# Fused patch tokenizer and transformer layer: the tokenizer's weight splits, window sums, biases and tail in another order

## What was changed

The weights are loaded from the tenth convolution tile on, all of them, the integer ones into the upper half of the kv tile instead of the finished patches. Each load has a semaphore. The high part of w_qkv is written by ScalarE after convolution tile 13, the integer weights are scaled by VectorE after the statistics of tile 16, their high parts are written by ScalarE ahead of the queries, and the low parts by GpSimd ahead of the query products; the kv copies of tiles 9 and on wait for those. Means and aggregates become additions of halves. The second mean and the second normalisation are spread over the kv tiles. The biases of the local projection and of the class token are added on VectorE instead of by one-row matmuls. In the tail, the second probabilities come ahead of the first aggregate, the local outputs are transposed after both global products, the patch products come after the transposes of the global scores, and the exponential ahead of the patch copies.

```diff
@@ -107,12 +107,7 @@
-        ints = patches[:].rearrange("p k n -> p (k n)").bitcast(I32)
-        gu_int = ints[:, 0:CK * 2 * HID].rearrange("p (k n) -> p k n", k=CK)
-        gu_float = gu_int.bitcast(F32)
-        d_int = ints[:, CK * 2 * HID:CK * 2 * HID + HK * C].rearrange("p (k n) -> p k n", k=HK)
-        d_float = d_int.bitcast(F32)
-        used = [CK * 2 * HID + HK * C]
+        used = [0]
@@ -130,6 +125,12 @@
         kv = sb("kv", NT, 2 * C)
+        ints = kv[:, WIN:NT, :].rearrange("p t c -> p (t c)").bitcast(I32)
+        gu_int = ints[:, 0:CK * 2 * HID].rearrange("p (k n) -> p k n", k=CK)
+        gu_float = gu_int.bitcast(F32)
+        d_int = ints[:, CK * 2 * HID:CK * 2 * HID + HK * C].rearrange("p (k n) -> p k n", k=HK)
+        d_float = d_int.bitcast(F32)
+        half_sums = kv[:, 0:2, :].rearrange("p t c -> p (t c)").rearrange("p (n c) -> p n c", c=C)
...
         agg = late(RT, C)
+        half_sums1 = late(4, C)
+        cls_row = late(C)
...
+        qkv_loaded, gu_loaded, d_loaded = sem("qkv_loaded"), sem("gu_loaded"), sem("d_loaded")
...
         CLS_AT = 14
-        Q1_AT = 5
+        QKV_AT = 13
+        SCALE_AT = 16
+        RED1_AT = 3
+        Q1_AT = 7
...
-            pool.dma_start(rows[0:1], a["rows"]).then_inc(weights_loaded, 16)
+            pool.dma_start(rows[:], a["rows"][0].partition_broadcast(P)).then_inc(weights_loaded, 16)
             pool.wait_ge(conv_done, LOADS[-1] + 1)
-            for dst, src in ((qkv_full[:, :, 0:2 * C], a["w_qk"]), (qkv_full[:, :, 2 * C:3 * C], a["w_v"]), (w.out[:], a["w_out"]),
-                             (gu_int[:, :, 0:HID], a["w_gate"]), (gu_int[:, :, HID:2 * HID], a["w_up"]),
-                             (d_int, a["w_down"])):
-                if src is a["w_gate"]:
-                    pool.wait_ge(conv_done, NT)
-                pool.dma_start(dst, src.rearrange("(k p) n -> p k n", p=P)).then_inc(main_loaded, 16)
+            for dst, src, done in ((qkv_full[:, :, 0:2 * C], a["w_qk"], qkv_loaded),
+                                   (qkv_full[:, :, 2 * C:3 * C], a["w_v"], qkv_loaded),
+                                   (gu_int[:, :, 0:HID], a["w_gate"], gu_loaded),
+                                   (gu_int[:, :, HID:2 * HID], a["w_up"], gu_loaded),
+                                   (d_int, a["w_down"], d_loaded), (w.out[:], a["w_out"], main_loaded)):
+                pool.dma_start(dst, src.rearrange("(k p) n -> p k n", p=P)).then_inc(done, 16)
...
             pool.dma_start(w.out_bias[:], a["b_out"].partition_broadcast(P)).then_inc(main_loaded, 16)
+            pool.wait_ge(qkv_high, 1)
+            pool.tensor_tensor(w.qkv_lo[:], qkv_full[:], w.qkv[:], ALU.subtract).then_inc(qkv_split, 1)
+            pool.wait_ge(gu_high, 1)
+            pool.tensor_tensor(w.gu_lo[:], gu_float, w.gu[:], ALU.subtract).then_inc(gu_split, 1)
+            pool.wait_ge(d_high, 1)
+            pool.tensor_tensor(w.d_lo[:], d_float[:, 0:SPLIT, :], w.d_high[:], ALU.subtract).then_inc(d_split, 1)
+
             def qk_product(t):
...
-            pool.wait_ge(qkv_high, 1)
-            pool.tensor_tensor(w.qkv_lo[:], qkv_full[:], w.qkv[:], ALU.subtract).then_inc(qkv_split, 1)
-            pool.wait_ge(gu_high, 1)
-            pool.tensor_tensor(w.gu_lo[:], gu_float, w.gu[:], ALU.subtract).then_inc(gu_split, 1)
...
-            pool.wait_ge(d_high, 1)
-            pool.tensor_tensor(w.d_lo[:], d_float[:, 0:SPLIT, :], w.d_high[:], ALU.subtract).then_inc(d_split, 1)
...
             for t in range(WIN, NT):
                 evac_pe(t)
+                if t == QKV_AT:
+                    act.wait_ge(qkv_loaded, 32)
+                    act.activation(w.qkv[:], qkv_full[:], ACT.Copy).then_inc(qkv_high, 1)
             rsqrt(rstd[:, WIN:NT], mv[:, WIN:NT, 1], mv_ready, 2, rstd_ready)
-            rsqrt(rrs[:, 1:2], rmv[:, 1, 1:2], red_mv_ready, 2, red_rstd_ready)
+            act.wait_ge(gu_scaled, 1)
+            act.activation(w.gu[:], gu_float, ACT.Copy).then_inc(gu_high, 1)
+            act.wait_ge(d_scaled, 1)
+            act.activation(w.d_high[:], d_float[:, 0:SPLIT, :], ACT.Copy).then_inc(d_high, 1)
...
             for t in range(NT):
+                if t == WIN:
+                    act.wait_ge(gu_split, 1)
+                    act.wait_ge(d_split, 1)
                 evac_kv(t)
+                if t == RED1_AT:
+                    rsqrt(rrs[:, 1:2], rmv[:, 1, 1:2], red_mv_ready, 2, red_rstd_ready)
                 if t == Q1_AT:
...
                 evac_gkv(j)
+            act.wait_ge(gs_T, 1)
+            act.activation(gsT[0:H8, :], gsT[0:H8, :], ACT.Exp).then_inc(ge_ready, 1)
             for j in range(RT):
                 evac_patch(j)
-            act.wait_ge(main_loaded, 16 * 12)
-            act.activation(w.qkv[:], qkv_full[:], ACT.Copy).then_inc(qkv_high, 1)
-            act.wait_ge(gu_scaled, 1)
-            act.activation(w.gu[:], gu_float, ACT.Copy).then_inc(gu_high, 1)
-            act.wait_ge(gs_T, 1)
-            act.activation(gsT[0:H8, :], gsT[0:H8, :], ACT.Exp).then_inc(ge_ready, 1)
-            act.wait_ge(d_scaled, 1)
-            act.activation(w.d_high[:], d_float[:, 0:SPLIT, :], ACT.Copy).then_inc(d_high, 1)
+            act.wait_ge(main_loaded, 16 * 7)
...
                 for t in range(j * WIN, (j + 1) * WIN):
                     dve.wait_ge(pe_ready, t + 1)
                     step(dve.bn_stats(st[:, t, :], pe[:, t, :]))
+                    if t == SCALE_AT:
+                        dve.wait_ge(gu_loaded, 32)
+                        dve.tensor_scalar(gu_float, gu_int, SCALE_Q, None, ALU.mult).then_inc(gu_scaled, 1)
+                        dve.wait_ge(d_loaded, 16)
+                        dve.tensor_scalar(w.d[:], d_int[:, SPLIT:HK, :], SCALE_Q, None, ALU.mult)
+                        dve.tensor_scalar(d_float[:, 0:SPLIT, :], d_int[:, 0:SPLIT, :], SCALE_Q, None, ALU.mult
+                                          ).then_inc(d_scaled, 1)
...
-            def patch_hats(j):
                 dve.wait_ge(mv_ready, j + 1)
-                for t in range(j * WIN, (j + 1) * WIN):
+                for t in range(j * WIN + n0, j * WIN + n1):
...
+            def mean_of_eight(j, part):
+
+                x, t0 = half_sums if j == 0 else half_sums1, j * WIN
+                if part == 0:
+                    link(dve.tensor_tensor(x[:, 0:4, :], pe[:, t0:t0 + 4, :], pe[:, t0 + 4:t0 + 8, :], ALU.add))
+                else:
+                    link(dve.tensor_tensor(x[:, 0:2, :], x[:, 0:2, :], x[:, 2:4, :], ALU.add))
+                    link(dve.tensor_tensor(x[:, 0, :], x[:, 0, :], x[:, 1, :], ALU.add))
+
             def window_mean(j):
-                link(dve.tensor_reduce(red[:, j, :], pe[:, j * WIN:(j + 1) * WIN, :].rearrange("p n c -> p c n"),
-                                       AX.X, ALU.add))
+                x = half_sums if j == 0 else half_sums1
+                link(dve.tensor_tensor(red[:, j, :], x[:, 0, :], pe[:, j * WIN + 8, :], ALU.add))
                 link(dve.tensor_scalar(red[:, j, :], red[:, j, :], 1.0 / WIN, None, ALU.mult))
                 stats(rst[:, j, :], rmv[:, j, :], red[:, j, :], red_mv_ready)
...
             patch_stats(0)
+            mean_of_eight(0, 0)
+            mean_of_eight(0, 1)
             window_mean(0)
-            patch_hats(0)
+            patch_hats(0, 0, WIN)
...
             patch_stats(1)
-            window_mean(1)
...
             def aggregate(j):
+                x = hat[:, j * WIN:(j + 1) * WIN, :]
                 dve.wait_ge(pv_prod, j + 1)
-                dve.tensor_reduce(agg[:, j, :], hat[:, j * WIN:(j + 1) * WIN, :].rearrange("p n c -> p c n"),
-                                  AX.X, ALU.add).then_inc(agg_ready, 1)
+                for n in (4, 2, 1):
+                    link(dve.tensor_tensor(x[:, 0:n, :], x[:, 0:n, :], x[:, n:2 * n, :], ALU.add))
+                dve.tensor_tensor(agg[:, j, :], x[:, 0, :], x[:, 8, :], ALU.add).then_inc(agg_ready, 1)
...
+            def output_turned(j):
                 dve.wait_ge(lo_tr, j + 1)
-                dve.tensor_copy(loT[:, j].rearrange("p c n -> p (c n)"), cols(4 + j, 0, C)).then_inc(lo_T, 1)
+                dve.tensor_copy(loT[:, j].rearrange("p c n -> p (c n)"), cols(2 + j, C, C)).then_inc(lo_T, 1)
             for t in range(NT):
                 kvT_tile(t)
-                if t == 1:
+                if t in (0, 1):
+                    mean_of_eight(1, t)
+                if t == 2:
+                    window_mean(1)
+                if 3 <= t < 8:
+                    patch_hats(1, 2 * t - 6, min(2 * t - 4, WIN))
+                if t == RED1_AT + 2:
                     dve.wait_ge(red_rstd_ready, 2)
                     dve.wait_ge(red_mv_ready, 2)
                     dve.tensor_scalar(rhat[:, 1, :], red[:, 1, :], rmv[:, 1, 0:1], rrs[:, 1:2], ALU.subtract, ALU.mult
                                       ).then_inc(red_hat_ready, 1)
-                if t == 3:
-                    patch_hats(1)
```

(49 more changed lines are left out.)

## The program it belongs to

```python
pe = conv(pixel_values, conv_w, stride 14)                    # 9 windows' patches of 256 features
red = grid.mean(axis=(3, 5))                                  # mean of the 9 patches of a window
q = _ln(red, la_ln_q_g, la_ln_q_b) @ la_wq
kv = _ln(win, la_ln_kv_g, la_ln_kv_b) @ la_wkv
attn = softmax(einsum('bhnd,bhnkd->bhnk', q * scale, k_))     # over the 9 patches
agg = einsum('bhnk,bhnkd->bhnd', attn, v_)
local_out = red + agg @ la_proj_w + la_proj_b
gq = _ln(class_emb, ga_ln_q_g, ga_ln_q_b) @ ga_wq
gkv = _ln(local_out, ga_ln_kv_g, ga_ln_kv_b) @ ga_wkv
gattn = softmax(einsum('bhd,bhnd->bhn', gq * scale, gk))      # over the 4 windows
cls_out = cls + einsum('bhn,bhnd->bhd', gattn, gv) @ ga_proj_w + ga_proj_b
patch_out = local_out @ mod_w + mod_b
h = concat([patch_out, cls_out, txt])
# then h += attention(layernorm(h)), h += mlp(layernorm(h)), with w_gate, w_up, w_down as int32 / 127
```

## Where the time went without the edit

| | |
|---|---|
| median of 3 runs | 1001.99 us (1000.81 to 1004.78) |
| the profiled execution, its time and its span | 1002.96 us, 1001.0 us |
| first load of a token by the transformer | 166.93 us |
| TensorE busy 0 to 58 us, granted clock | 44.24 us, 0.94 |
| 67 to 111 us | 36.81 us, 0.97 |
| 111 to 167 us | 27.40 us, 0.56 |
| 167 to 1001 us | 676.17 us, 0.91 |
| moved in the first three slices of 25 us | 301, 290, 109 GB/s |

### Profiler output for the unedited kernel

How to read it: one execution, slowest core, us unless ns; L and a number is a source line. 1 busy time by engine, 2 the same in 40 slices (tenths; PEclk the granted TensorE clock), 3 DMA queues, 4 the chain that set the end, 5 groups by cost and what they waited for, 6 DMA issues and landing times.

```text
span 1001.0 us, 17710 instructions
## 1 busy us (share of the span) xinstructions
PE 787.9 (79%) x7154; PEld 654.0 (65%) x7154; DVE 627.0 (63%) x1369; ACT 644.6 (64%) x690; POOL 495.9 (50%) x433
## 2 busy tenths in 40 slices
PE   4978562665188988898989788979888898979788
PEld 3854221453167776687768677867777687868587
DVE  0555633264297578657865975697579658866652
ACT  0212130369968896789778868977896789779220
POOL 3033323487166556646754575475556643744021
PEclk9989665768569999999999999999998999889879
DMA  9830001201001100100010011000000000010000
GB/s 301 290 109 1 0 11 34 63 1 32 0 2 32 33 2 28 41 24 1 28 64 1 29 32 33 1 29 33 33 1 29 32 2 1 28 33 1 28 1 28
DMA packets 23314, 36.89 MB, mean 37 GB/s; under 512 B 1425, under 2 KB 20497, under 8 KB 23105
## 3 DMA queue, kind: packets, MB, share of 16 engines
q1 hardware_dynamic: 21344, 29.40, 8.8%
q0 software_dynamic: 1888, 6.36, 2.0%
HBM read 30.05 MB, written 10.75 MB: 41 GB/s over the span
## 4 chain that ended last, share of the span: by engine, by line
PE 38%; DVE 23%; ACT 14%; issue 4%; POOL 3%; DVEq 1%; DMA 0%; SPq 0%; POOLq 0%; ACTq 0%
PE ps L1381 11%; DVE key_mass L1197 6%; PE ps L1442 4%; DVE scores L1163 4%; PE ps L1297 4%; PE ps L1399 4%; PE ps L1316 3%; PE ps L1422 3%; DVE stats L1111 3%; ACT scores L1019 3%; ACT scores L1022 3%; PE ps L1412 3%; PE ps L1345 2%; ACT scores L1040 2%; ACT scores L1037 2%
## 5 line engine op out<-in xcount | busy, mean ns | idle before, releaser
L900 POOL TENSOR_TENSOR scores<-ln_one_plus_cos,scores 82x1312 f32<-82x1312 f32 x64 | 190.4, 2986 | 64.7 <-DVE h_in L1148 42.4
L1197 DVE TENSOR_REDUCE key_mass<-scores 82x16 f32<-82x1312 f32 x64 | 94.9, 1482 | 32.5 <-ACT scores L1040 32.5
L893 POOL TENSOR_TENSOR v_weighted<-v_weighted 82x256 f32<-82x256 f32 x64 | 39.1, 611 | 142.2 <-DVE v_weighted L1200 142.1
L1163 DVE TENSOR_SCALAR scores<-ps 82x1312 f32<-82x1312 f32 x64 | 96.4, 1506 | 18.4 <-PE ps L1316 18.3
L1381 PE MATMUL ps<-x2T,w_gate_up 128*128 128x328 f32 x384 | 94.7, 328 | 15.3 <-DVE oT L1179 11.4
L1179 DVE TENSOR_TENSOR oT<-ps,oT 128x328 f32<-128x328 f32 x96 | 47.6, 496 | 88.2 <-ACT oT L1031 87.4
L1316 PE MATMUL ps<-qT,kT 32*82 32x164 f32 x1024 | 60.3, 356 | 45.1 <-DVE scores L1163 43.1
L1381 PE MATMUL ps<-x2T_lo,w_gate_up 128*128 128x328 f32 x384 | 90.6, 318 | 5.6 <-DVE x2T_lo L1141 5.6
L915 POOL CAST hidden_high<-oT 128x328 fp32r<-128x328 f32 x64 | 29.3, 457 | 127.7 <-DVE oT L1183 127.7
L1381 PE MATMUL ps<-x2T,w_gate_up_lo 128*128 128x328 f32 x384 | 90.4, 316 | 0.0
L988 ACT ACTIVATE ln_one_plus_cos<-scores 82x1312 f32<-82x1312 f32 x64 | 82.4, 1287 | 7.8 <-POOL scores L900 6.2
(11 more groups left out here) (200 smaller groups left out, 2060.1 us busy)
## 6 DMA issues: line engine op xcount, KB each, us to landing
h_in<-tokens SPq DMA_DIRECT2D x8, 640.0 KB, 4.4
h_bias<-tokens SPq DMA_DIRECT2D x8, 640.0 KB, 4.4
out<-h SPq DMA_DIRECT2D x8, 640.0 KB, 3.4
tokens<-in_txt SPq DMA_DIRECT2D x1, 4928.0 KB, 35.9
patches<-in_patches SPq DMA_DIRECT2D x1, 2304.0 KB, 22.3
patches<-in_patches SPq DMA_DIRECT2D x1, 1536.0 KB, 17.4
h_in<-tokens SPq DMA_DIRECT2D x8, 128.0 KB, 4.4
h_bias<-tokens SPq DMA_DIRECT2D x8, 128.0 KB, 4.3
```

The lines of the kernel that those rows point to most:

```text
L900: pool.tensor_tensor(sc[0:S, s, :], lnp[0:S, s % 2, :], sc[0:S, s, :], ALU.subtract).then_inc(x_ready, 1)
L1163: dve.tensor_scalar(sc[0:S, s, :].rearrange("p (b n) -> p b n", b=4), ps[0:S, 0:4, 0:2 * PAIR], -1.0 + COS_EPS, 1.0 - COS_EPS, ALU.max, AL ...
L1197: dve.tensor_reduce(mass[0:S, k % 2, at], sc[0:S, 2 * k + i, :].rearrange("p (h q) -> p h q", q=S), AX.X, ALU.add).then_inc(mass_ready, 1)
```

## Expected

The change acts on the tokenizer's first 167 us; the 834 us behind wait for its last store, so savings arrive in full. Front +2 us and tail -13.7 us sum to about -12 us: 990 us, between 982 and 996.

## On the chip

Change in run time: -1.3%.

The changed kernel took 989.78 us (median of 4 runs, 987.2 to 991.92) against 1002.0 us before: a ratio of 0.9873, with a 95% interval of 0.9847 to 0.9899. Its profiled execution took 989.07 us.

What follows compares the result with a forecast made beforehand.

Steps and rivals of the forecast that it cites:

- a front of the kv tiles that loses 2 us: Start of the kv tiles: tiles start about where they did, VectorE is held, normalisation gives some back; together +2 us.
- a tail that wins 13.7 us: Tail, up to the tokenizer's last store: reordered probabilities, biases, weight copy and multiply leave the chain; together -13.7 us.
- the reduction of 3.99 us: Ahead of the first kvT: it goes, but tiles still wait for ScalarE's gq copy behind weight splits, so start unchanged.
- GpSimd's hold on VectorE: First kv tiles: the block by GpSimd's 6.64 us low part moves here, against the halving sums; 2 to 3 us lost.
- the second normalisation in pieces: Kv tiles: splitting the second normalisation, a block of 3.67 us, gives back about 1.5 us.
- The 1 us for the weight loads: Front: the weight loads, now beside the text copy, may hold VectorE another 1 us.
- The wait for the weight copies ahead of the exponential: Tail: the weight copy of 2.75 us in front of the exponential leaves, with its start; -3 us.
- the block of the multiply: Tail: the blocked VectorE multiply falls from 6.22 to about 0.4 us; -5.8 us.
- the last bias products: Tail: the last bias products, 1.96 us, go; -1.9 us.
- The projection's biases and the output's transposes: Tail: the projection's bias products and the output's transposes leave the chain; -2 us.
- The aggregates: Tail: a 4.01 us reduction leaves ahead of the second probabilities, 2.5 us of halving sums return behind; both aggregates -3 us.
- The patch products: Tail, TensorE: they now stand between the scores' transposes and those of the probabilities; +2 us.

## Afterwards

### Why the forecast met the time, and which of its steps did not hold

The forecast was 990 us, as the sum of a front of the kv tiles that loses 2 us and a tail that wins 13.7 us. The time, 989.78 us, agrees. Most terms held too, but in the tail two did not, with opposite signs, and in the front a loss that the forecast did not have took the place of one that did not come; that the sum came out so close is in part luck.

**The main cause.** The gain comes from two parts: the second window mean and normalisation spread over the kv tiles (alone 993.3 us, ratio 0.992) and the tail with its aggregates, biases and order (alone 991.1 us, ratio 0.9896); the kernel before, run beside them, took 1001.76 us. Together, with the weight split left in the tail, they give 986.27 us (ratio 0.9839). The move of the weight split to the front, the largest piece of the change, gives little or nothing: alone 999.44 us (0.9969, 0.9948 to 0.9991), and with it the changed kernel is at 0.9873 against 0.9839 without it, whose intervals just overlap. It takes 7.4 us from the tail (48.65 to 41.26 us) and costs 10.0 us in the front, from the convolution's end to the maximum of the second row tile's scores (44.22 to 54.18 us). So the traces of before and after alone, which show 8.9 us less of waits in the tail where the split stood, point to the wrong part as the source of the gain.

**The front: three terms held, one did not come, and the clock was missing.** The forecast held that the reduction of 3.99 us leaves, but the tiles start as late, behind ScalarE's weight copies. So it was: from the convolution's end to the copy of gq, the class token's query, it took 7.17 us before, 6.60 us after, and 2.24 us with the split in the tail. It priced GpSimd's hold on VectorE at 2 to 3 us. Two halving sums took 4.30 and 2.45 us beside the subtractions and 0.68 and 0.42 us when those were cut to 16 columns, and the products of the fifth kv tile began 2.8 us sooner after gq then. It gave 1.5 us back for the second normalisation in pieces: the gap that its block of 3.67 us left in TensorE's products before, 1.7 us, is gone. The 1 us for the weight loads did not come: VectorE's scaling at 54.18 us followed its statistics without a wait.

What the forecast did not have is TensorE's clock. TensorE waited for gq for 5.2 us after the first tile's transposes and then ran at first at the lower of its two levels, 1.2 of 2.4 GHz (granted clock 0.67 in the window below): the products of the first kv tile took 3.62 us, and 1.88 us where the tiles followed at once. The windows (us, busy us and count of PE, PEld, DVE, ACT, POOL, then the granted clock) of the changed kernel:

```profile
62.60:71.60 9.00, 7.23 (x14) 3.31 (x14) 8.09 (x7) 1.19 (x2) 9.00 (x4) 0.67 0.00 0
```

and of the kernel with the split put back:

```profile
59.90:66.00 6.10, 6.07 (x21) 3.08 (x22) 5.89 (x15) 1.22 (x3) 4.51 (x8) 1.00 1.02 383
```

But this wait is not of the change's making: in the kernel before, TensorE stood for 5.74 us at the same place and also came back slow.

```profile
65.83 0.66 PE L587 MATMUL ps<-ident,pe 128*128 128x128 f32 x2 [5.74 <-issue]
...
66.28 3.20 PE L600 MATMUL ps<-la_wkv,kvT 128*128 128x512 f32 x4
...
69.54 1.88 PE L600 MATMUL ps<-la_wkv,kvT 128*128 128x512 f32 x4
```

The first two tiles took 3.62 and 2.71 us in the changed kernel, 3.20 and 1.88 before, and 3.62 and 2.29 in the kernel with only one GpSimd subtraction moved later in the tail, whose instructions up to there are those of before. So what the clock adds to the front of the changed kernel, 1.3 us in these two and 1.5 us in two late tiles, is about what single executions of the same instructions differ by. The front lost 2.9 us in the profiled executions, close to the 2 us forecast only with this. Taken singly its two parts are far larger: the spread mean and normalisation alone won 7.0 us (51.24 to 44.22 us), and the split in front costs 10.0 us of that again: 4.4 us until gq, some 2.8 us at the held sums and some 2.7 us in the first tiles, which run at the full clock where gq comes at once.

**The hold itself.** Each VectorE addition, scaling or multiplication from SBUF to SBUF that ran into a GpSimd subtraction of the weights ended within a microsecond after it: 6.22 us for a multiply of 8x256 elements, 5.97 us for a scaling, 4.30 us for a sum. With that one subtraction moved behind the products with the values, in the kernel before, the multiply took 0.41 us, so its shape is not the reason. The Trainium skill, "SBUF — State Buffer", section "SBUF: two separate sides", says that the port pair that VectorE and GpSimd share is an exclusive lock, held for a whole instruction by the one that starts first. The rows here agree: the held operations named ended 0.15 to 0.56 us after the subtraction. Not every operation is held: the kvT copies, which read PSUM, took their usual 0.73 us in the middle of the 6.67 us subtraction, and a reciprocal of 8x64 elements in SBUF its usual 0.54 us in the 6.64 us one.

**The tail.** It lost 15.9 us, against 13.7 forecast. The wait for the weight copies ahead of the exponential (-3 us forecast, 3.1 measured), the block of the multiply (-5.8 and 5.8) and the last bias products (-1.9 and 1.9) were sized from rows and held. The projection's biases and the output's transposes gave 2.5 us (forecast 2). The aggregates failed: -3 us forecast, -0.9 measured. The second one shrank, from 4.03 to 2.85 us, but it began no sooner, 8.6 us after the second row tile's maximum against 8.4 before. The first one, which was a reduction of 4.01 us ahead of the probabilities, now stands between the weighted values and the second: its sums ran beside GpSimd's weighted values and took 3.68 us where those of the second took 2.40, and then VectorE waited 0.78 us for TensorE's transposes. The second one before:

```profile
118.20 4.03 DVE L483 TENSOR_REDUCE patches<-pe 128x256 f32<-128x2304 f32 x1 [1.10 <-POOL pe L218]
```

The patch products failed in sign: +2 us forecast for TensorE being busy between the two groups of transposes, while the scores' transposes came 1.5 us earlier, no longer behind the patch products, and the later ones did not wait, 142.34 us against the softmax's end at 142.28.

**What stays open.** The 2.6 us earlier end of the convolution and the 1.6 us longer transformer are within the scatter of the other kernels. Whether the split costs anything with everything else in place, as its medians say by 3.5 us, is not settled by intervals that overlap. Which of the pieces of the tail's part (aggregates, biases, order) carries how much was read from the timelines and not run singly.

### What to carry to other kernels

Before moving filler work off the last stretch, look at what the engines do where it lands: here the same 6.6 us of GpSimd held VectorE in either place, and in either place ScalarE's copies of the weights stood ahead of a copy or an exponential that others waited for. Undo each part of a mixed change once, since the waits that vanish from a trace may have come back elsewhere. Dropping an operation wins nothing where another engine fills the same time: without its reduction of 3.99 us the changed kernel still needed 6.60 of 7.17 us from the convolution's end to gq, and 2.24 us once ScalarE's copies were gone as well.

### What the runs showed of the hardware

I had not expected that a GpSimd memset holds VectorE too: with two memsets of 2.65 and 0.92 us and a subtraction of 3.42 us in a row, nine normalisations went from 3.04 to 11.39 us. One of them alone lasted 5.61 us, until 0.15 us behind the second memset; it began about 2 us before the profile has the first one start, and why is open. Nor that an idle stretch of 5.2 us costs TensorE more than itself: 2.6 us over the next two kv tiles (3.62 and 2.71 us against 1.88 each), and 1.3 us after 5.7 us in the kernel before (3.20 and 1.88).
